# Ternary feed-forward layer of a four-layer kernel: weight slices split two units ahead, output scaling moved to GpSimd, and the second half's normalization moved one attention slot later

**Profiler page.** How to read it: one execution, slowest core, us unless ns; L and a number is a source line. 1 busy time by engine, 2 the same in 40 slices (tenths; PEclk the granted TensorE clock), 3 DMA queues, 4 the chain that set the end, 5 groups by cost and what they waited for, 6 DMA issues and landing times.

```text
span 1060.0 us, 16621 instructions
## 1 busy us (share of the span) xinstructions
PE 977.0 (92%) x5882; PEld 860.5 (81%) x5882; DVE 812.9 (77%) x1714; ACT 416.9 (39%) x1039; POOL 469.2 (44%) x619
## 2 busy tenths in 40 slices
PE   5899949989898879999999999999999999999876
PEld 4677737767676778999999999999999899999655
DVE  6767786888787678678787787787788778777676
ACT  5445533332332244334434344344333433433553
POOL 6855343353542262334443443443343343574553
PEclk9999978999999989999999999999999999999898
DMA  8356323525330100010211011011011010010002
GB/s 308 122 214 220 123 99 110 189 95 202 121 119 31 42 1 2 1 61 1 100 41 60 2 40 60 1 41 59 3 40 48 14 41 29 3 60 31 1 1 80
DMA packets 16068, 74.59 MB, mean 70 GB/s; under 512 B 2160, under 2 KB 2544, under 8 KB 12912
## 3 DMA queue, kind: packets, MB, share of 16 engines
q1 hardware_dynamic: 15984, 73.50, 19.4%
HBM read 71.39 MB, written 2.10 MB: 69 GB/s over the span
## 4 chain that ended last, share of the span: by engine, by line
PE 74%; DVE 11%; issue 7%; POOL 5%; ACT 2%; DMA 1%; ACTq 0%; DVEq 0%; POOLq 0%
PE bank L1166 19%; PE bank L1168 19%; PE bank L1167 18%; PE bank L1373 4%; PE bank L1278 3%; PE bank L1279 3%; PE bank L1410 3%; POOL x L430 1%; PE bank L1292 1%; PE bank L1293 1%; DVE stats L790 1%; POOL probs L589 1%; PE bank L1192 1%; DVE stats L805 1%; DVE sq_lo L881 1%
## 5 line engine op out<-in xcount | busy, mean ns | idle before, releaser
L589 POOL TENSOR_SCALAR probs<-probs,row_inv 128x128 f32<-128x128 f32 (+1 forms) x256 | 103.7, 427 | 139.3 <-DVE row_inv L1139 139.3
L535 POOL TENSOR_TENSOR qT<-q_by_cos,q_by_sin 128x512 f32<-128x512 f32 x64 | 82.6, 1291 | 180.9 <-DVE q_by_sin L1017 180.9
L722 ACT ACTIVATE probs<-probs,neg_max 128x128 f32<-128x128 f32 (+1 forms) x256 | 113.5, 445 | 96.0 <-DVE neg_max L1046 96.0
L1278 PE MATMUL bank<-xn_hi,f_hi 128*128 128x512 f32 x224 | 94.2, 421 | 15.6 <-DVE f_lo L919 14.2
L1012 DVE TENSOR_TENSOR q_by_cos<-bank,cos_sin_T 128x512 f32<-128x512 f32 x64 | 44.3, 692 | 68.5 <-PE bank L1168 65.9
L1279 PE MATMUL bank<-xn_lo,f_hi 128*128 128x512 f32 x224 | 92.1, 411 | 0.0
L1017 DVE TENSOR_TENSOR q_by_sin<-bank,cos_sin_T 64x512 f32<-64x512 f32 x128 | 88.2, 689 | 4.0
L708 ACT ACTIVATE pT_hi<-bank 128x512 fp32r<-128x512 f32 x96 | 57.3, 599 | 64.2 <-PE bank L1373 64.2
L1038 DVE CUSTOM_DVE_ANT_0 probs<-bank,masks 128x128 f32<-128x128 f32 (+1 forms) x256 | 78.0, 350 | 1.5 <-PE bank L1410 0.5
L1166 PE MATMUL bank<-xn_hi,qkv_even_hi 128*128 128x256 f32 x256 | 74.7, 292 | 4.7 <-DVE q_by_sin L1017 2.9
L1166 PE MATMUL bank<-xn_hi,qkv_odd_hi 128*128 128x256 f32 x256 | 74.8, 292 | 0.0
(11 more groups left out here) (166 smaller groups left out, 3174.4 us busy)
## 6 DMA issues: line engine op xcount, KB each, us to landing
f_raw<-f_w SPq DMA_DIRECT2D x42, 768.0 KB, 4.3
wo_raw<-a_wo SPq DMA_DIRECT2D x8, 1024.0 KB, 8.7
qkv_even_raw<-l_qkv SPq DMA_DIRECT2D x4, 1536.0 KB, 6.3
qkv_odd_raw<-l_qkv SPq DMA_DIRECT2D x4, 1536.0 KB, 7.2
lwo_even_raw<-l_wo SPq DMA_DIRECT2D x4, 1024.0 KB, 4.8
lwo_odd_raw<-l_wo SPq DMA_DIRECT2D x4, 1024.0 KB, 4.9
a_raw<-a_w SPq DMA_DIRECT2D x8, 320.0 KB, 7.0
x<-x_in SPq DMA_DIRECT2D x8, 256.0 KB, 4.7
```

The costliest lines, as they stand in the source:

```text
L535: nc.gpsimd.tensor_tensor(qT[:, u % 2, :, 2 * j:2 * j + 2, :].rearrange("p t h c -> p h t c"), q_by_cos[:].rearrange("p (h t c) -> p h t c ...
L589: nc.gpsimd.tensor_scalar(probs[:, c], probs[:, c], row_inv[:, j:j + 1], 1.0, ALU.mult, ALU.mult).then_inc(probs_set, 1)
L722: nc.scalar.activation(probs[:, c], probs[:, c], ACT.Exp, bias=neg_max[:, j:j + 1], scale=SCALE, accum_out=row_sum[:, j:j + 1]).then_inc(e ...
L1278: nc.tensor.matmul(o, hi, xn_hi[:, k, c], start=k == 0, stop=False)
```

**Starting point.**

| what | value |
|---|---|
| median of 3 runs | 1059.1 us (1058.92 to 1062.98) |
| the profiled execution, its own time | 1061.87 us |
| its span in the trace | 1060.0 us |
| PE busy | 977.0 us (92%) |
| PEld busy | 860.5 us (81%) |
| DVE busy | 812.9 us (77%) |
| POOL busy | 469.2 us (44%) |
| ACT busy | 416.9 us (39%) |
| mean granted TensorE clock | 0.972 |
| layer 2, first gate matmul to last down matmul | 161.8 to 345.4 us |

**Computes.**

```python
# layer 1: attention against a fixed memory M, z (8 kv heads, one query head used of each four)
# layer 2: feed-forward with weights in {-1, 0, 1}, FF = 1792
gate_w = gate_t.astype(jnp.float32) * gate_s[:, None]
up_w = up_t.astype(jnp.float32) * up_s[:, None]
down_w = down_t.astype(jnp.float32) * down_s[:, None]
hidden = jax.nn.silu(x_flat @ gate_w.T) * (x_flat @ up_w.T)
out_flat = hidden @ down_w.T
# layer 3: rotary attention in 4 sequences of 256, sliding window 128, 32 query heads, 8 kv heads
# layer 4: dequantized linear layer, 512 x 512, plus bias
```

**Patch.** Four things. (1) POOL splits slice q+2, not q+1, in unit q, and DVE forms its remainder in the same unit; a slice is now held in two pieces, gate and up in a ring of three, down in a ring of four, each piece with its own semaphores. Slice 2 is loaded only after layer 1's last accumulation. (2) The outputs of the down product were taken out of PSUM, scaled by `down_row` and stored by one DVE operation a tile; now ACT copies them out and POOL multiplies in place. (3) The test of exact weights has its two bodies exchanged: the one that runs now stands second, under Else. (4) The norms of pair (2, 0) start one unit later and those of (2, 1) one unit earlier; the pairs (2, 2) and (2, 3) are normalized one slot apart and end a slot later. Placement of tiles, the waits that follow from it and the semaphores' declarations are left out.

```diff
...
@@ -50,7 +51,7 @@
 QKV_AT = {6: [(2, 0), (2, 1)], 7: [(2, 2), (2, 3)]}
-LWO_AT = {1: [(1, 0), (1, 1)], 2: [(1, 2), (1, 3)]}
+LWO_AT = {2: [(1, 0), (1, 1)], 3: [(1, 2), (1, 3)]}
 for _g in range(2, KV):
@@ -62,7 +63,7 @@
 LWO_IN_FFN = {6: (0, 0), 12: (0, 1), 20: (0, 2), 21: (0, 3)}
-NORM_IN_FFN = {(1, 2): 1, (1, 3): 7, (2, 0): 16, (2, 1): 22}
+NORM_IN_FFN = {(1, 2): 1, (1, 3): 7, (2, 0): 17, (2, 1): 21}
@@ -137,9 +138,12 @@
         f_raw = place("f_raw", F_AT, [P, 2, F_W], I32)
-        f_hi_at = (F_AT + 2 * F_W, F_AT + 4 * F_W, 0)
-        f_hi = [place(f"f_hi{s}", f_hi_at[s], [P, F_W], F32R) for s in range(3)]
-        f_lo = [place(f"f_lo{s}", f_hi_at[s] + F_W, [P, F_W], F32R) for s in range(3)]
+        gu_at = (F_AT + 2 * F_W, F_AT + 2 * F_W + 2 * GU_W, 0)
+        down_at = (F_AT + 2 * F_W + 4 * GU_W, F_AT + 2 * F_W + 4 * GU_W + 2 * HID, 2 * GU_W, 18944)
+        gu_hi = [place(f"gu_hi{s}", at, [P, GU_W], F32R) for s, at in enumerate(gu_at)]
+        gu_lo = [place(f"gu_lo{s}", at + GU_W, [P, GU_W], F32R) for s, at in enumerate(gu_at)]
+        down_hi = [place(f"down_hi{s}", at, [P, HID], F32R) for s, at in enumerate(down_at)]
+        down_lo = [place(f"down_lo{s}", at + HID, [P, HID], F32R) for s, at in enumerate(down_at)]
         silu = place("silu", 3072, [P, 2, HALF])
...
@@ -337,7 +344,7 @@
                 else:
-                    sync.wait_ge(f_lo_set, q - 1)
+                    sync.wait_ge(down_lo_set, q - 1)
                 sync.dma_start(f_raw[:, q % 2, :], f_w[q % FT, :, :]).then_inc(f_loaded[q % 2], 16)
@@ -373,12 +380,13 @@
                     check_slice(f)
-            for q in range(3):
+            for q in range(2):
                 load_slice(q)
             sync.dma_start(down_row[:], down_s).then_inc(down_in, 16)
+            load_slice(2)
             load_slice(3)
@@ -475,11 +483,19 @@
                 if q >= 3:
-                    pool.wait_ge(f_down, 4 * (q - 2))
+                    pool.wait_ge(f_up, q - 2)
                 if q == 2:
                     pool.wait_ge(a_acc, TILES * KV)
-                nc.gpsimd.tensor_scalar(f_hi[q % 3][:], f_raw[:, q % 2, :], 1.0, 1.0, ALU.mult, ALU.mult)\
-                    .then_inc(f_hi_set, 1)
+                nc.gpsimd.tensor_scalar(gu_hi[q % 3][:], f_raw[:, q % 2, 0:GU_W], 1.0, 1.0, ALU.mult, ALU.mult)\
+                    .then_inc(gu_hi_set, 1)
+                if q >= 4:
+                    pool.wait_ge(f_down, 4 * (q - 3))
+                nc.gpsimd.tensor_scalar(down_hi[q % 4][:], f_raw[:, q % 2, GU_W:F_W], 1.0, 1.0, ALU.mult, ALU.mult)\
+                    .then_inc(down_hi_set, 1)
+
+            def scale_down(t):
+                pool.wait_ge(f_copied, t + 1)
+                nc.gpsimd.tensor_tensor(acc[:, t, :], acc[:, t, :], down_row[:], ALU.mult).then_inc(f_acc, 1)
@@ -511,8 +527,10 @@
             def unit(q):
-                if 1 <= q < UNITS - 1:
-                    split_slice(q + 1)
+                if q < UNITS - 2:
+                    split_slice(q + 2)
+                if FT + 1 <= q <= FT + 4:
+                    scale_down(q - FT - 1)
                 for k, p in norms_at(q, 0):
...
@@ -553,10 +572,10 @@
                 first, second, third = u < SLOTS, 1 <= u <= SLOTS, u >= 2
-                if u == 2:
-                    power_in(2, 2)
-                if u == 3:
-                    power_in(2, 3)
+                if u in (2, 3):
+                    power_out(2, u)
+                if u in (3, 4):
+                    power_in(2, u - 1)
                 if first:
@@ -571,12 +590,11 @@
                     split_qkv(g, k)
-                if u == 0:
-                    power_out(2, 2)
-                    power_out(2, 3)
-                if u == 1:
-                    add_x(2, 2)
-                    add_x(2, 3)
+                if u < 2:
+                    scale_down(4 + 2 * u)
+                    scale_down(5 + 2 * u)
+                if u in (2, 3):
+                    add_x(2, u)
                 if SLOTS - 4 <= u < SLOTS:
@@ -674,6 +692,11 @@
+            def copy_down(j):
+                for t in range(4 * j, 4 * j + 4):
+                    act.wait_ge(f_down, 4 * (FT * (j + 1) - 1) + t % 4 + 1)
+                    nc.scalar.activation(acc[:, t, :], bank[4 + t % 4][:, :], ACT.Copy).then_inc(f_copied, 1)
+
             def unit(q):
@@ -683,6 +706,8 @@
                     high_part(k, 2 * p + 1)
+                if q == FT + 1:
+                    copy_down(0)
                 f, s = q % FT, q % 2
@@ -696,6 +721,7 @@
                 unit(q)
+            copy_down(1)
@@ -722,13 +748,10 @@
-                if u == 1:
-                    norm_out(2, 2)
-                    norm_out(2, 3)
-                if u == 2:
-                    norm_in(2, 2)
-                if u == 3:
-                    norm_in(2, 3)
+                if u in (2, 3):
+                    norm_out(2, u)
+                if u in (3, 4):
+                    norm_in(2, u - 1)
                 if second:
@@ -754,9 +777,9 @@
                     oT(1)
-                if u in (2, 3):
-                    high_part(2, 2 * u)
-                    high_part(2, 2 * u + 1)
+                if u in (3, 4):
+                    high_part(2, 2 * u - 2)
+                    high_part(2, 2 * u - 1)
                 if second:
@@ -915,9 +938,12 @@
             def slice_low(q):
-                dve.wait_ge(f_hi_set, q + 1)
-                nc.vector.tensor_tensor(f_lo[q % 3][:], f_raw[:, q % 2, :], f_hi[q % 3][:].bitcast(F32), ALU.subtract)\
-                    .then_inc(f_lo_set, 1)
+                dve.wait_ge(gu_hi_set, q + 1)
+                nc.vector.tensor_tensor(gu_lo[q % 3][:], f_raw[:, q % 2, 0:GU_W], gu_hi[q % 3][:].bitcast(F32),
+                                        ALU.subtract).then_inc(gu_lo_set, 1)
+                dve.wait_ge(down_hi_set, q + 1)
+                nc.vector.tensor_tensor(down_lo[q % 4][:], f_raw[:, q % 2, GU_W:F_W], down_hi[q % 4][:].bitcast(F32),
+                                        ALU.subtract).then_inc(down_lo_set, 1)
...
@@ -968,10 +987,8 @@
                     low_part(k, 2 * p + 1)
-                if q == FT + 1:
-                    scale_down(0)
-                if 1 <= q < UNITS - 1:
-                    slice_low(q + 1)
+                if q < UNITS - 2:
+                    slice_low(q + 2)
                 f, s = q % FT, q % 2
...
@@ -1058,13 +1074,10 @@
-                if u == 1:
-                    shift_out(2, 2)
-                    shift_out(2, 3)
-                if u == 2:
-                    shift_in(2, 2)
-                if u == 3:
-                    shift_in(2, 3)
+                if u in (2, 3):
+                    shift_out(2, u)
+                if u in (3, 4):
+                    shift_in(2, u - 1)
                 if first:
@@ -1098,9 +1111,6 @@
                     products(1)
-                if u == 0:
-                    stats_out(2, 2)
-                    stats_out(2, 3)
                 if second:
@@ -1118,15 +1128,17 @@
                     negate(1)
-                if u in (2, 3):
-                    low_part(2, 2 * u)
-                    low_part(2, 2 * u + 1)
+                if u in (3, 4):
+                    low_part(2, 2 * u - 2)
+                    low_part(2, 2 * u - 1)
                 for g, k in QKV_AT.get(u, ()):
                     lwo_low(g, h)
+                if u in (2, 3):
+                    stats_in(2, u)
                 if u in (1, 2):
-                    stats_in(2, u + 1)
+                    stats_out(2, u + 1)
                 norming = u - 3 >= SLOTS - 4
...
@@ -1264,7 +1276,7 @@
                 def gate_or_up(q, a):
-                    pe.wait_ge(f_lo_set, q + 1)
+                    pe.wait_ge(gu_lo_set, q + 1)
                     if a == 0 and q >= 2:
@@ -1274,7 +1286,7 @@
                         w = slice((a * KT + k) * P, (a * KT + k + 1) * P)
-                        hi, lo = f_hi[s][:, w], f_lo[s][:, w]
+                        hi, lo = gu_hi[s][:, w], gu_lo[s][:, w]
                         nc.tensor.matmul(o, hi, xn_hi[:, k, c], start=k == 0, stop=False)
@@ -1282,12 +1294,13 @@
                 def down(q):
-                    f, s = q % FT, q % 3
-                    hi, lo = f_hi[s][:, 2 * KT * P:F_W], f_lo[s][:, 2 * KT * P:F_W]
+                    f = q % FT
+                    hi, lo = down_hi[q % 4][:], down_lo[q % 4][:]
                     pe.wait_ge(hid_lo_set, q + 1)
+                    pe.wait_ge(down_lo_set, q + 1)
                     for t in range(4):
                         if q == FT:
-                            pe.wait_ge(f_acc, t + 1)
+                            pe.wait_ge(f_copied, t + 1)
                         o, c = bank[4 + t][:, :], slice(t * P, (t + 1) * P)
@@ -1311,10 +1324,10 @@
             low = pe.value_load(inexact[0:1, 0:1].bitcast(I32))
-            with pe.If(low == 0):
+            with pe.If(low != 0):
+                second_layer(False)
```

(34 more changed lines are left out.)

**Predicted.** PE was taken to bound both stages, losing time to waits and the slow clock that follows them. The terms 14 + 5 + 2 + 2 - 4 gave 19 us gained, so 1040 us, with a range of 1032 to 1050 us.

**Effect.** New time over old: 0.9898, so faster.

The changed kernel took 1049.27 us (median of 4, 1048.03 to 1051.18) against 1059.59 us before (median of 4): a ratio of 0.9898 with a 95% interval of 0.9872 to 0.9924, so it is 10.3 us faster. The profiled execution spans 1047.5 us.

A forecast was written before the change was run, and what follows sets the result against it.

The forecast's parts named there:

- Late remainders cost 19 us and 14 of them are gained.: Layer 2: PE's 14.2 us of f_lo waits plus 3 x 1.6 us slow clock; splitting two units ahead gains 14 us.
- The gap behind the branch, 1.8 us, goes; 2 us.: PE's "issue" gap of 1.8 us behind the branch should go, since the body that runs stands last; 2 us gained.
- Layer 3's slots: 5 us for POOL's smaller share, 2 us for DVE, 4 us given back.: Second slot gains 3 us waiting, 2 us clock; DVE's output scaling gains about 2 us; norms in a further slot cost 4.
- The way to the other side: Slices' waits turn wholly into hid_lo waits, later norms stall slots 3 to 5 by 5 us each: 1065 us; slower 0.04.

**Why the prediction was right in direction and range, and half off in size.**

The forecast was 1040 us with a range of 1032 to 1050; it came to 1049.27, only 0.7 us inside the upper edge. Of the 19 us that its sum had, 10.3 came. The main cause of the outcome: the weight slices' remainders no longer hold up TensorE, since POOL may round a slice's gate and up part once the up product of three slices back is done, and since it does so two units ahead (a unit is the work on one of the 28 slices). With both taken back the kernel took 1056.32 instead of 1049.27 us, 5.9 us by the ratios to the kernel before, whose intervals are apart. In layer 2 the two parts are worth about 3.1 and 2.7 us: between DVE's first and last `hid` product (silu times up, one in each unit) passed 172.9 us before, 166.2 us in the changed kernel, 168.9 us with the split one unit ahead, and 172.0 us with the wait for the down product put back as well. Nearly half of the 9 us that are missing from the forecast was taken back in one unit, by two norms that meet.

These parts do not make up the whole. With the norms' starts put back layer 2 takes 161.5 us, 11.4 less than before, and the two parts account for 5.8 of them if they add up. The rest was not isolated. One share of it is the scaling of the first half's outputs, which left DVE: the unit that held it took 7.14 us before and 5.84 us in the run with both parts taken back. No run puts that scaling back alone.

**"Late remainders cost 19 us and 14 of them are gained."** This is the step that failed, in size. The prediction took the waits for a slice's remainder (f_lo) and the slow clock behind them as the price, and allowed about 5 us for waits that come back for the remainder of hid (hid_lo). The 14.2 us of waits for f_lo did vanish, but layer 2 gained 6.7 us (172.9 to 166.2): 12 us of that price did not come back, 4.3 of them by the norms' starts (below), 8 without those. TensorE still waits 7.6 us for hid_lo and 3.2 us for silu. A norm that passes through DVE, POOL and ACT in order costs nearly the same as before in its own two units: 8.85 and 7.54 us between hid products for the second pair of token tiles, against 8.17 and 8.72. The three units behind it did get shorter (5.05, 6.11 and 4.39 us against 5.71, 6.47 and 5.59), but not through the second unit of look-ahead: with the split one unit ahead they took 5.07, 6.12 and 4.38.

**What wasn't in the sum: the norm starts.** That the norms of pairs (2, 0) and (2, 1) begin in units 17 and 21 rather than 16 and 22 has no term in the prediction. It brings the end of one norm and the begin of the next into unit 22, which then took 13.05 us instead of 5.48. With the starts put back and all else kept, the unit took 4.40 us, units 15 to 27 took 74.9 instead of 79.2 us, and the kernel 1045.99 us: this part of the change cost 4.3 us by the trace and 3.5 us by the ratios, whose intervals overlap.

**What wasn't in the sum: DVE's and POOL's longer splits.** One f_lo took 1.79 us in the mean. The two pieces take 1.37 and 1.05, 2.42 us together, or 17.6 us more over 28 slices, far more than the 5.4 us that DVE saves on eight scalings of 0.68. Yet this is no net load: DVE's whole busy time fell from 812.9 to 802.5 us, because other remainders got shorter, hid_lo from 27.7 to 22.3 us in all. The rows of DVE, in layers 1 and 2 (busy us, mean ns), before and changed:

```profile
L919 DVE TENSOR_TENSOR f_lo<-f_raw,f_hi 128x1536 fp32r<-128x1536 int32 x28 | 50.0, 1786 | 2.3 <-POOL f_hi L481 2.2
```

```profile
L942 DVE TENSOR_TENSOR gu_lo<-f_raw,gu_hi 128x1024 fp32r<-128x1024 int32 x28 | 38.2, 1365 | 1.0 <-POOL gu_hi L489 0.9
L945 DVE TENSOR_TENSOR down_lo<-f_raw,down_hi 128x512 fp32r<-128x512 int32 x28 | 29.4, 1051 | 0.0
```

Undisturbed, gu_lo takes 1.22 and down_lo 0.69 us, against 1.75 us for f_lo, so the cut by itself costs 0.15 us a slice, 4 us in all. The rest is overlap with POOL. In 11 of its 28 executions down_lo started while POOL was rounding, adding to x or scaling, and took 1.31 to 1.79 us; in the other 17 it took 0.68 to 0.69. Around 302 us, where gu_lo and down_lo took 1.84 and 1.52 us, POOL's gu_hi took 2.02 us instead of 1.05. The Trainium skill, "SBUF — State Buffer", section "SBUF: two separate sides", says that a DVE operation with two inputs in SBUF and a GpSimd operation that reads SBUF need the same port pair, one holding it for a whole instruction while the other is blocked. The trace agrees in that the operation that starts second is the one stretched: where down_lo ran alone and gu_hi started beside it, down_lo kept its 0.68 to 0.69 us, and gu_hi took up to 1.31 us instead of 1.05. POOL's small `rstd`, running at the start of four down_lo of 0.68 to 0.69 us, stretched none of them. No run here isolates it. How much of the missing gain these longer operations make up wasn't tried; that DVE's busy time fell speaks against a large share.

**"The gap behind the branch, 1.8 us, goes; 2 us."** Right, perhaps too low. With the branch put back alone the kernel took 1052.89 us, 3.6 us more by medians and 2.9 by ratios (the intervals overlap), and the trace had its gap again. At the entry into layer 3, from the last hid product to the first q product, the jump alone cost 1.5 us (8.78 against 7.25), and before the change, where 16 matmuls behind the gap also ran at half the clock, 3.6 us (10.84). The prediction's reason, that the body that runs stands last, holds only in this sense: the jump moved to the begin of layer 2, where TensorE waits for layer 1's norms, and the first gate matmul started only 0.14 us later for it. The clock's part isn't settled further: with the branch put back it fell 35 us later than in the trace of before. The Trainium skill, "Runtime: NRT & Kernel Launch", section "Instruction fetch mechanics", says that a taken branch out of the instructions already fetched makes the sequencer fetch its target by DMA first. The trace agrees as far as it goes, though it doesn't say which engine a block is for: with the branch put back, blocks of 16384 bytes moved on the instruction queue at 335.4, 340.7 and 344.1 us, around the gap, where the changed kernel had one; in the changed kernel two moved at 150.6 and 154.1 us, around the begin of layer 2, where the other had none.

**"Layer 3's slots: 5 us for POOL's smaller share, 2 us for DVE, 4 us given back."** The first two attention slots of layer 3 were to gain from less POOL work ahead of the probabilities and from a faster clock, the later ones to lose by the moved norms. The gain of 3 us that this leaves was about 2 at most, by what the slots were worth when put back (the scaling of the first half's outputs lies in layer 2 and wasn't part of that). Of DVE's 2 us nothing showed at the entry into layer 3: with the second half's scaling back on DVE the first q product came as early as without it, 7.24 against 7.25 us behind the last hid product. Slots 1 and 2 did gain: the q products came 5.4 us earlier. Behind them 6.2 us were given back, 4 us forecast. DVE now waits at the start of one more slot for POOL's `rstd`, which stands behind the scaling of the probabilities: 11.6 us in all instead of 8.2. The slow clock was not saved but moved: the 12 us at 0.81 of before are gone, and 0.72 stood from 356 to 362 us and 0.84 from 391 to 402 us in their place. What each of the two is worth wasn't tried. With all of the slots put back the time was 1052.65 us, 2.2 us more by the ratios, but only 0.9 us more in the trace's stretch, where runs of one code differ by 2.7. So this term isn't settled beyond "0 to 2 us".

**The way to the other side**, waits that turn wholly into waits for hid_lo and stall the slots as well, at 1065 us, was the right mechanism at the wrong strength. It came at 7.6 us of waits, not 14. With DVE's remainders placed behind hid_lo, a kernel on that other side was indeed seen, 1066.31 us, by another route: the remainder's end starts the next load, the slices landed later, and POOL's norm work stood behind its waits for them (45.4 us over layer 2 instead of 30.9 us).

**What to carry to other kernels.**

Looking further ahead removes a wait only up to the next one in the same engines' order: before crediting a whole wait, walk the in-order queue that produced it and ask what else stands in it ahead of the next thing the bottleneck needs. When a schedule is a table of start units, lay the last step of each entry against the first of the next; two multi-engine chains in one unit cost about 4 us here, as much as or more than either of the look-ahead's parts brought. A mean duration that grew is not yet added load: look at the engine's busy time as a whole. A jump can be made cheap by letting it fall where its engine waits anyway. Moving a producer can also delay what its end releases, as the load here, so look at who waits for its semaphore besides the consumer in mind.

**What the runs showed of the hardware.**

- A PE branch that jumps over a large body left PE idle for 1.8 us (1.4 us in the second kernel that had it), with three blocks of 16384 bytes on the instruction queue within 9 us around the gap, where the kernel without the jump there moved one in 20 us. With the jump moved to where PE waits for other engines, the first product behind it started at 159.90 instead of 159.76 us.
- TensorE's granted clock fell in different places in runs whose layer 3 is the same. From 60 to 65 us behind the last `hid` product it was 0.85, 0.77, 1.00, 0.64 and 0.68 in five of them, and these slots took 632.4 to 635.1 us, the shortest where it was 1.00. A single trace doesn't decide on 2 us there, whereas layer 2's halves repeat within 0.5 us.
- A DVE remainder of 128x512 takes 0.69 us alone, and 1.3 to 1.8 us when it starts while a rounding, addition or scaling of POOL is running (11 of 28 cases). POOL's rounding of 128x1024 goes from 1.05 to as much as 2.02 us beside DVE's remainders. Both show as longer instructions, not as idle time.
